# The weights' block of a four-stage transformer kernel, merged into the first attention's program

## The edit

The weights' block as a program of its own is gone, with its barrier. The four large weights lie in pairs of heads, one head on partitions 0 to 63 and the other on 64 to 127, in memory that the attention uses later. The query weights arrive and are folded in two halves: the first before the latent, the second after project(0). The small products come behind it, and the value weights are folded two pairs at a time in slots 0 and 1, through the banks of the transposes. The loads are spread over three queues: key and query weights on SyncE's, activations, constants and value weights on ScalarE's, and the second attention's weights on GpSimd's. GpSimd's loads for the experts wait until project(1) is done.

```diff
-def layer0_attention(nc, X, folded, C, A, s_const, meanwhile):
+def layer0_attention(nc, X, folded, C, A, meanwhile):
...
-        with ExitStack() as pctx:
-            W = Held(nc, pctx, "a0w")
-            wqT = W.sb("wqT", [LD, H, D])
-            wkT = W.sb("wkT", [LD, H, LD])
-            wvT = W.sb("wvT", [LD, H, LD])
-            wo = W.sb("wo", [LD, H, D])
...
-                    sp.dma_start(wqT[:], A["wqT"]).then_inc(s_wqk, 16)
-                    sp.dma_start(wkT[:], A["wkT"]).then_inc(s_wqk, 16)
-                    sp.dma_start(wvT[:], A["wvT"]).then_inc(s_wvo, 16)
-                    sp.dma_start(wo[:], A["wo"]).then_inc(s_wvo, 16)
-                    for c in range(2):
-                        sp.dma_start(wdn2[:, :, c, :], A["wdn"].rearrange("(k p) c -> p k c", p=P)
-                                     ).then_inc(s_wdn, 16)
-                    sp.dma_start(xT[0][:], A["xT"][0:1, :, :].rearrange("o (k p) t -> p (o k) t", p=P)
-                                 ).then_inc(s_xT, 16)
-                    sp.dma_start(C.ident[:], A["ident"]).then_inc(s_const, 16)
-                    sp.dma_start(C.mask[:], A["mask"]).then_inc(s_const, 16)
-                    sp.wait_ge(s_const, 32)
-                    sp.wait_ge(s_wdn, 32)
-
-                @blk.tensor
-                def _(pe):
-                    pe.wait_ge(s_wqk, 32)
-                    for k in range(KT):
-                        for half in range(2):
-                            n = 2 * k + half
-                            if n >= 2:
-                                pe.wait_ge(s_cp, n - 1)
-                            for h in range(8):
-                                hh = 8 * half + h
-                                ins = pe.matmul(pqk[n % 2][:, h * LD:(h + 1) * LD],
-                                                wqT[:, hh, k * P:(k + 1) * P], wkT[:, hh, :],
-                                                start=True, stop=True)
-                            ins.then_inc(s_qk, 1)
...
-                    pe.wait_ge(s_wvo, 32)
-                    for p in range(NPAIR):
-                        if p >= 2:
-                            pe.wait_ge(s_cv, p - 1)
-                        for c in range(2):
-                            ins = pe.matmul(pvo[p % 2][LD * c:LD * (c + 1), 0:D], wvT[:, 2 * p + c, :],
-                                            wo[:, 2 * p + c, :], start=True, stop=True)
-                        ins.then_inc(s_vo, 1)
-                    pe.wait_ge(s_vc, 1)
-                    pe.matmul(ps[0][:, 0:P], vc[:], woT[:], start=True, stop=True).then_inc(s_p, 1)
...
+        wqT = C.probs[:, 0:2, :].rearrange("p r t -> p (r t)")[:, 0:NPAIR * D].rearrange("p (q d) -> p q d", d=D)
+        wkT = C.probs[:, 2, 0:NPAIR * LD].rearrange("p (q c) -> p q c", c=LD)
...
+        FOLDS = NPAIR // 2
...
+        wo = yT[:, 0:4, :].rearrange("p r t -> p (r t)").rearrange("p (q d) -> p q d", d=D)
+        wvT = yT[:, 4, :].rearrange("p (q c) -> p q c", c=LD)
...
+        ps_fold = [ps_trans, ps_score[0:2]]
...
+                sp.dma_start(wkT, A["wkT"]).then_inc(s_wkT, 16)
+                for f in range(2):
+                    pairs = slice(FOLDS * f, FOLDS * (f + 1))
+                    sp.dma_start(wqT[:, pairs, :], A["wqT"][:, pairs, :]).then_inc(s_wqT[f], 16)
...
+                def fold_queries(f):
+                    pe.wait_ge(s_wkT, 16)
+                    pe.wait_ge(s_wqT[f], 16)
+                    for q in range(FOLDS):
+                        for k in range(KT):
+                            for c in range(2):
+                                rows, to = slice(LD * c, LD * (c + 1)), LD * (FOLDS * k + q)
+                                last = pe.matmul(ps_fold[f][c][:, to:to + LD],
+                                                 wqT[rows, FOLDS * f + q, P * k:P * (k + 1)],
+                                                 wkT[rows, FOLDS * f + q, :], start=True, stop=True)
+                    last.then_inc(s_fold, 1)
+
+                def fold_second():
+                    pe.wait_ge(s_w1, 16 * 10)
+                    pe.matmul(ps_y[:, 0:P], wdq[:], wuqT[:], start=True, stop=True)
+                    for c in range(2):
+                        pe.matmul(ps_y[:, P:2 * P], wdkv[:, c, :], wukT[:, c, :], start=c == 0, stop=c == 1)
+                    pe.matmul(ps_y[:, 2 * P:3 * P], wkr[:], wqr[:], start=True, stop=True)
+                    for c in range(2):
+                        last = pe.matmul(ps_y[0:HD, 3 * P:4 * P], wuvT[:, c, :], wdkv[:, c, :],
+                                         start=c == 0, stop=c == 1)
+                    last.then_inc(s_small, 1)
+
+                def fold_last():
+                    pe.wait_ge(s_vc, 1)
+                    pe.wait_ge(s_c, 4)
+                    pe.matmul(ps_y[:, 0:P], vc[:], woT[:], start=True, stop=True).then_inc(s_last, 1)
+
+                def fold_values(i):
+                    pe.wait_ge(s_wvo, 32)
+                    if i >= 2:
+                        pe.wait_ge(s_cv, i - 1)
+                    for q in range(2):
+                        for c in range(2):
+                            rows = slice(LD * c, LD * (c + 1))
+                            last = pe.matmul(ps_trans[i % 2][rows, D * q:D * (q + 1)], wvT[rows, 2 * i + q, :],
+                                             wo[rows, 2 * i + q, :], start=True, stop=True)
+                    last.then_inc(s_vo, 1)
...
+                    if g in (0, FOLDS):
+                        pe.wait_ge(s_wqk, 4 if g else 2)
...
+                    if n == 0:
+                        pe.wait_ge(s_wqk, 4)
...
+                        if n == 0 and grp == 0:
+                            pe.wait_ge(s_ident, 16)
+                            pe.wait_ge(s_cv, FOLDS)
...
+                fold_queries(0)
                 latent(0)
                 project(0)
+                fold_queries(1)
+                fold_second()
                 for n in SLOTS_ALL:
                     if n < NHEAD0:
                         scores(n)
+                    if n == 0:
+                        fold_values(0)
+                        fold_values(1)
+                    if n == 1:
+                        fold_last()
+                        fold_values(2)
+                        fold_values(3)
...
+                def keep_folded(f):
+                    act.wait_ge(s_fold, f + 1)
+                    for c in range(2):
+                        act.activation(wqk[:].rearrange("p k (q c d) -> p k q c d", c=2, d=LD)
+                                       [:, :, FOLDS * f:FOLDS * (f + 1), c, :],
+                                       ps_fold[f][c][:].rearrange("p (k q d) -> p k q d", k=KT, d=LD),
+                                       ACT.Copy, scale=LD ** -0.5).then_inc(s_wqk, 1)
+
+                act.dma_start(xT[0][:], A["xT"][0:1, :, :].rearrange("o (k p) t -> p (o k) t", p=P)
+                              ).then_inc(s_xT, 16)
+                for c in range(2):
+                    act.dma_start(wdn2[:, :, c, :], A["wdn"].rearrange("(k p) c -> p k c", p=P)).then_inc(s_wdn, 16)
+                act.dma_start(C.mask[:], A["mask"]).then_inc(s_mask, 16)
+                act.dma_start(wvT, A["wvT"]).then_inc(s_wvo, 16)
+                act.dma_start(wo, A["wo"]).then_inc(s_wvo, 16)
+                act.dma_start(C.ident[:], A["ident"]).then_inc(s_ident, 16)
+                keep_folded(0)
                 keys(0)
                 q_high(0)
+                keep_folded(1)
...
+                def weights_second():
+                    dve.wait_ge(s_w1, 16 * 10)
+                    dve.tensor_scalar(qk_norm[:, 0:1], qk_norm[:, 0:1], HD ** -0.5, None, ALU.mult
+                                      ).then_inc(s_c, 1)
+                    dve.wait_ge(s_small, 1)
+                    for n, to in enumerate((SQ, SK, SG)):
+                        dve.tensor_tensor(w[:, to, :], ps_y[:, P * n:P * (n + 1)], block[:], ALU.mult
+                                          ).then_inc(s_c, 1)
+                    dve.tensor_copy(vc[:], ps_y[0:HD, 3 * P:4 * P]).then_inc(s_vc, 1)
+
+                def weights_last():
+                    dve.wait_ge(s_last, 1)
+                    dve.tensor_tensor(w[:, SV, :], ps_y[:, 0:P], block[:], ALU.mult).then_inc(s_c, 1)
+
+                def keep_values(i):
+                    dve.wait_ge(s_vo, i + 1)
+                    dve.tensor_copy(wvo[:, 2 * i:2 * i + 2, :],
+                                    ps_trans[i % 2][:].rearrange("p (q d) -> p q d", d=D)).then_inc(s_cv, 1)
+
                 keys(0)
                 q_low(0)
+                weights_second()
+                dve.wait_ge(s_mask, 16)
                 for n in SLOTS_ALL:
                     for b, t in out_tiles(n, ADD, LAST_ADD):
                         add(b, t)
                     if n < NHEAD0:
                         mask_max(n)
+                    if n == 0:
+                        keep_values(0)
```

(87 more changed lines are left out.)

## The computation

```python
# first attention, H=16, HD=LD=64
q = einsum('bld,dhk->blhk', x, Wq)
latent = einsum('bld,dc->blc', x, Wkv_down)
k = einsum('blc,chk->blhk', latent, Wk_up)
v = einsum('blc,chk->blhk', latent, Wv_up)
attn = softmax(where(causal, einsum('bqhd,bkhd->bhqk', q, k) / sqrt(64), min))
out = einsum('bqhd,hdo->bqo', einsum('bhqk,bkhd->bqhd', attn, v), Wout)
x = layernorm(x + out)
```

## Baseline

| What | Before |
|---|---|
| Median of 3 runs | 1758.01 us |
| Profiled execution, time | 1759.73 us |
| Its span | 1757.8 us |
| TensorE (PE) busy | 1607.7 us, 91% |
| VectorE (DVE) busy | 1201.9 us, 68% |
| ScalarE (ACT) busy | 1015.7 us, 58% |
| TensorE busy, 0 to 10 us | 0.00 us |
| TensorE busy, 10 to 24 us | 13.56 us |
| TensorE busy, 24 to 36.4 us | 11.36 us |
| TensorE busy, 36.4 to 44 us | 5.99 us |
| TensorE busy, 44 to 54 us | 6.63 us |
| TensorE busy, 54 to 64 us | 7.76 us |
| TensorE busy, 64 to 74 us | 9.79 us |

### Profiler output for the unedited kernel

How to read it: one execution, slowest core, us unless ns; L and a number is a source line. 1 busy time by engine, 2 the same in 40 slices (tenths; PEclk the granted TensorE clock), 3 DMA queues, 4 the chain that set the end, 5 groups by cost and what they waited for, 6 DMA issues and landing times. The chain is left out here.

```text
span 1757.8 us, 29390 instructions
## 1 busy us (share of the span) xinstructions
PE 1607.7 (91%) x9060; PEld 1115.9 (63%) x9060; DVE 1201.9 (68%) x4134; ACT 1015.7 (58%) x2544; POOL 461.5 (26%) x843
## 2 busy tenths in 40 slices
PE   7899999999999999987799976889899988899996
PEld 4667676767677676753588744656556655466765
DVE  1787888888887878755655457788888776125345
ACT  1686766766676767633434364667677766643340
POOL 1000101010101010100275376667676643200001
PEclk9999999999999999998899978999999999999998
DMA  4211111212111111102055528788788786000000
GB/s 107 77 31 47 38 49 43 49 39 52 37 49 43 49 38 40 38 7 96 15 174 162 131 66 155 136 141 150 123 146 134 117 123 119 1 7 24 12 24 30
DMA packets 82632, 128.47 MB, mean 73 GB/s; under 512 B 14640, under 2 KB 40704, under 8 KB 82352
## 3 DMA queue, kind: packets, MB, share of 16 engines
q1 hardware_dynamic: 71232, 100.11, 28.6%
q0 software_dynamic: 9664, 25.93, 5.7%
q10 hardware_dynamic: 1584, 0.55, 0.2%
HBM read 73.59 MB, written 35.65 MB: 62 GB/s over the span
## 5 line engine op out<-in xcount | busy, mean ns | idle before, releaser
L416 ACT ACTIVATE c_probs<-c_probs,a_negmax 128x128 f32<-128x128 f32 (+3 forms) x512 | 279.6, 550 | 0.0
L2004 DVE CUSTOM_DVE_ANT_0 a_junk<-a_ps_score,c_mask 128x128 f32<-128x128 f32 (+3 forms) x512 | 220.3, 487 | 76.1 <-PE a_ps_score L1633 68.2
L1853 ACT ACTIVATE c_probs<-a_ps_st 128x384 f32<-128x384 f32 (+1 forms) x384 | 191.5, 530 | 125.9 <-PE a_ps_st L1655 124.2
L421 ACT ACTIVATE c_probs<-a_ps_trans 128x512 f32<-128x512 f32 (+1 forms) x256 | 124.7, 487 | 215.0 <-PE a_ps_trans L334 214.0
L476 DVE CUSTOM_DVE_ANT_0 c_probs<-a_ps_score,c_mask 128x128 f32<-128x128 f32 (+3 forms) x512 | 219.7, 485 | 19.6 <-PE a_ps_score L318 18.6
L334 PE MATMUL a_ps_trans<-c_ident,c_probs 128*128 128x128 f32 x1280 | 188.7, 278 | 17.8 <-DVE c_probs L493 16.1
L334 PEld LDWEIGHTS a_ps_trans<-c_ident,c_probs 128*128 128x128 f32 x1280 | 147.3, 141 | 87.4 <-issue 39.3
L1655 PE MATMUL a_ps_st<-a_qs,a_ks 128*128 128x512 f32 (+3 forms) x512 | 153.8, 371 | 40.7 <-ACT c_probs L1853 20.4
L539 POOL TENSOR_SCALAR a_rstd<-a_mv 128x4 f32<-128x4 f32 x8 | 1.8, 230 | 704.6 <-DVE a_mv L506 704.6
L317 PE MATMUL a_ps_score<-a_kh,a_qs 128*128 128x128 f32 (+3 forms) x512 | 167.4, 351 | 6.9 <-issue 4.5
L493 DVE TENSOR_SCALAR c_probs<-c_probs,a_recip 128x128 f32<-128x128 f32 (+3 forms) x512 | 164.4, 384 | 4.5
(11 more groups left out here) (273 smaller groups left out, 3156.1 us busy)
## 6 DMA issues: line engine op xcount, KB each, us to landing
a_qs<-a_qlow SPq DMA_DIRECT2D x128, 128.0 KB, 2.2
bounce<-a_words SPq DMA_DIRECT2D x64, 256.0 KB, 6.2
a_qs<-bounce SPq DMA_DIRECT2D x128, 128.0 KB, 5.7
a_ks<-bounce SPq DMA_DIRECT2D x128, 128.0 KB, 6.2
slot_out<-m_y SPq DMA_DIRECT2D x80, 128.0 KB, 2.0
a_xT<-in_xT SPq DMA_DIRECT2D x8, 512.0 KB, 3.8
c_X<-in_x SPq DMA_DIRECT2D x8, 512.0 KB
token_rows<-c_X SPq DMA_DIRECT2D x8, 512.0 KB, 5.7
```

The source lines that it names most:

```text
L416: act.activation(at, at, ACT.Exp, scale=-1.0, bias=negmax[:, n % 4, i:i + 1], accum_out=rowsum[:, n % 4, i:i + 1]).then_inc(s_exp, 1)
L421: act.activation(probT[:, n % 4, TGCOL[grp]:TGCOL[grp] + TGLEN[grp]], ps_trans[(3 * n + grp) % 2][:, 0:TGLEN[grp]], ACT.Copy).then_inc(s_p ...
L1853: act.activation(probT[:, r8, col:col + width], ps_st[item % 2][:, 0:width], ACT.Exp).then_inc(s_stc, 1)
L2004: dve.tensor_tensor_reduce(out=junk[:, to:to + keys], in0=ps_score[g][:, at:at + keys], in1=C.mask[:, L - keys:L], scale=-1.0, scalar=3.0e ...
```

## Measured

The edit saved 1.4% of the run time.

The kernel after takes 1732.35 us (median of 6 runs, 1731.76 to 1742.37), the kernel before 1760.26 us beside it. The ratio is 0.986, with an interval of 0.9843 to 0.9878: faster by 21 to 28 us, where 12 was forecast and 1738 was the lower end of the range. The medians differ by 27.9 us, at the upper end of that interval: four of the six runs after lie between 1731.76 and 1732.56 us, the other two at 1736.89 and 1742.37.

A forecast was written before the change was run, and what follows sets the result against it. TensorE's order was taken to set the pace in the first 60 us: 13.3 us sooner to the first score, less 5.5 given back, about 8, plus some 4 for overlap, gives 12; predicted 1746 us, range 1738 to 1753.

The forecast's parts named there:

- the wait for the queries' low words: TensorE's idle 4.46 us ahead of scores(0), claimed to disappear behind the second half of the query fold.
- the overlap of a pair's two heads: In the folds, loads and matmuls of heads on different array rows might overlap: some 4 us, between none and about 10.
- the landing: Arrival of the query weights, 10.44 us before; over three queues beside the activations, the start was put at 9 to 12.
- First half of the query fold, to the latent: Start of TensorE's order: half of the 13.91 us query fold at its old cost, 7.0 us.
- Latent and project(0), to the second half: Between the two halves of the query fold: latent and project at their old cost, 6.0 us.
- Second half: Rest of the query fold, behind project(0), at its old cost: 7.0 us.
- Small products: Behind the second half of the query fold, ahead of the first score: 3.2 us.
- First score behind the weights' landing: From weights to first score on TensorE: 23.2 us instead of 36.5, so 13.3 us sooner.
- Given back in the first slots: Value folds (7.1 us) and last small product (0.8) in slots 0 and 1 cost 5.5 us of the gain.
- the 2.4 us gap: TensorE's wait ahead of scores(2), claimed as the only place in slots 0 and 1 that takes in the value folds.
- The prediction's rival: Queues delay the first half to about 16 us, value folds stall first slots by 12: 1762 us; no separate chance given.

## Review

### Why the prediction was wrong: right direction, half the size

By the medians the kernel got 27.9 us faster (1760.26 to 1732.35), by the interval of the ratio 21 to 28 us, and the cause lies in the program's first 60 us. The first matmul of the fourth head's scores starts at 36.04 us instead of 60.75, 24.7 us sooner. With the packing of the weights over 128 partitions alone, in the old separate block, it starts at 47.79: that part is worth 13.0 us. The merge into the attention's program gives the other 11.7 us; no run takes its parts (the barrier, the queues, the held-back loads of the experts) apart. The remaining 3 us between the two profiled runs fall in the second layer's attention, whose scores span 413 to 426 us in six programs that are alike there, so they are not put down to the change.

The prediction saw where the gain comes from: the serial block goes, and the wait for the queries' low words is filled. It summed 13.3 us up to the first score, gave 5.5 back to the value folds in the first slots, added 4 for the overlap of a pair's two heads and nothing for the landing, and said 12. Three steps of that sum failed, each by its size:

- The landing of the weights was put at no gain; it came 3.3 us sooner.
- The pieces on the way to the first score were priced by their rows before, less 4 us for the overlap. The way shrank by 8.8 us, by the overlap and by TensorE's clock, which was up for its second part and which the sum left out.
- Of the value folds, 5.5 us were to be given back in the first slots; it was 0.7, for the clock again and for a wait that took them in.

| Term, us | Predicted | Measured |
|---|---|---|
| Query weights landed | 9 to 12 | 7.1 |
| First half of the query fold, to the latent | 7.0 | 4.1 |
| Latent and project(0), to the second half | 6.0 | 6.4 |
| Second half | 7.0 | 1.9 |
| Small products | 3.2 | 1.9 |
| First score behind the weights' landing | 23.2 | 14.4 |
| Given back in the first slots | 5.5 | 0.7 |

The predicted pieces stand in the table without the 4 us for the overlap.

**The landing.** The prediction let the loads compete over three queues at the old speed. But the old loads, onto 64 partitions, moved only 191 GB/s from 3 to 10 us. With the packing alone and the old queues and order, the DMA moved 394 GB/s in that stretch, and the fold began at 6.96 us instead of 10.44. The Trainium skill, page "SBUF — State Buffer", section "Door 1: The DMA port swizzle", says that DMA bandwidth depends on how many of the memory's ports the partitions reach, and that partition bit 6 picks one of two ports. By that, 64 partitions from 0 on reach half of them, and the two rates here agree.

**The two heads on different rows.** The prediction knew of this and put it in at "some 4 us". At the lower clock the fold's records went from 217 ns each (13.91 us for 64) to 111 (7.09 us for 64) with the packing alone. In the kernel after, with the two heads folded one after the other and everything else kept, the halves took 6.26 and 3.39 us instead of 3.68 and 2.00, and the fourth head's scores started 3.6 us later. So taken by itself this term was sized well for the merged kernel. The Trainium skill gives a reason on the page "TensorEngine Tiling (Array Packing)", section "Key Properties": "Different tiles can execute LdWeights and Matmul in parallel". The trace agrees for these records, by a factor of two; the value folds, at 2.00 us without the alternation and 1.94 with it, show next to nothing of it. Since the loop that alternates the heads alternates their banks in PSUM too, it is not shown which of the two it needs.

**The clock.** This the prediction did not have at all: it priced each piece by its row before, and those rows were, but for the end of project(0), at TensorE's lower level. A load of a 128 x 128 stationary operand took 0.34 us in the latent and 0.19 us from 51.7 us on, and between 50 and 51 us the granted clock is 0.50. In the kernel after, the clock has risen by the time project(0) ends, near 17 us, and everything behind it up to the fourth head's scores runs at 2.4 GHz: the second half of the fold takes 2.00 us, where the first half took 3.68, and the first small product 0.49 us instead of 0.79. Put ahead of the latent, the second half took 3.66 us: it is its place in the order that makes it short. Without the alternation it still took only 3.39 us at that place, not 7.0, so clock and alternation multiply.

**What the first slots give back.** The prediction let only the 2.4 us gap take in the value folds and the last product, 7.9 us long. The folds there take 3.9 us (1.94 and 1.95) and the last product 0.5. The alternation is not what shortened them from 7.09 us, as the 2.00 us without it show; the clock is the likely reason. And the slots before were themselves slow: during the wait of 4.46 us the clock had fallen to 0.50, at about 44.6 us, so scores(0) and project(1) took 4.79 us from start to start of the next scores. Now they take 4.73 us with two value folds among them. The other folds stand in the wait for the second pair's low words, which shrinks from 2.4 to 0.9 us. With all value folds moved ahead of the slots this wait grew to 3.69 us, the clock fell, and the fourth head's scores started at 39.82 us instead of 36.04.

The terms add up: 3.3 us by the landing, and 8.8 us by the shorter way from there to the first score (23.2 to 14.4), make 12.1 us on top of the 13.3, which is the measured 25.4; less 0.7 given back, 24.7. Against the forecast 12 that is 3.3 us more for the landing, 4.8 more for the way than the 4 counted, and 4.8 less given back. These are single executions: with the same order up to there, project(0) took 2.90 us in the kernel after and 1.88 in the run with the value folds moved, because the clock rose sooner, so the split into terms is good to some 1.5 us. The prediction's rival, a late first half and stalled first slots, did not occur: the first half began 3.3 us sooner, and the slots gave back 0.7.

### What to carry to other kernels

A row's duration is a price at the clock that TensorE had there: before it is carried to another place, look at the same shape elsewhere in the trace, and at the waits that the change removes, since the clock can fall in them. When short work is to be moved, a wait of the same engine is a good place for it: here it cost little there and the clock stayed up, while the same work ahead of the wait started the fourth head's scores 3.8 us later. A weight with 64 rows is worth trying on 128 partitions with two of its matrices side by side: here this doubled the rate of the load and, with the two taken in turn, halved the fold of the query weights.

### What the runs showed of the hardware

- 13.9 us of unbroken matmuls of 64 rows by 64 columns did not raise TensorE's clock in the kernel before, nor did the small products and value folds behind them: the latent still ran at 3.75 us for four records. With the packing alone the clock rose within the value folds, near 21.7 us, and the latent took 1.96 us. In the kernel after it rose at the end of project(0), near 17 us, and in the run with both halves first during the latent, which took 3.10 us with project(0) behind it at 1.88.
- The granted clock shows 1.00 for the first 40 us of the kernel before and the first 17 us of the kernel after, although the rows there are at the lower level (3.75 us for four latent records, 1.96 with the packing alone). In those first stretches durations of one shape tell the level, and the granted clock does not.
- Waits of 4.46, 4.55, 3.69 and 2.16 us ahead of scores came with a fall of the granted clock, to 0.50 in the stretch behind them; with the 2.16 us the fall came half a microsecond after the scores had begun. Waits of 2.41 and 2.42 us ahead of the third head's scores, in the kernel before and with the packing alone, did not: the scores behind them ran at 1.00. So the length of the wait does not decide it alone, and what does was not tried.
